# A transformer and state-space block: one channel block convolved inside its projection, B'C in a bank of its own, statistics at another place, residual as an affine step

## What was changed

The C channels' block (`OWN`) has its four taps multiplied into its projection weights (ScalarE, 128x128 each) and is projected by four products with the tokens shifted by 0 to 3, added up in PSUM; ScalarE takes Silu from PSUM straight into `xbc`. VectorE convolves the other three blocks. From chunk 5 on, B'C is written to bank 3. The statistics of finished tiles stand behind `mix` in the vector engine's step, one step later than before. The residual x plus layernorm(x), which was sixteen normalisations on VectorE and one addition of 128x2048 on GpSimd, is sixteen in-place multiply-adds on VectorE.

```diff
+        OWN = CONV - 1
+        units = [u for u in range(2 * BATCH * CONV) if u % CONV < OWN]
+
+        def units_done(h, b):
+
+            return OWN * (BATCH * h + b + 1)
...
+        def g_bank(i):
+
+            return bank[1 if i < OWN_G else 3]
...
@@ GpSimd @@
-                pool.wait_ge(m_xn, BATCH)
-                pool.wait_ge(m_un[2], 1)
-                pool.tensor_tensor(x[:], x[:], xn[:, :, 0:D], ALU.add).then_inc(m_res, 1)
...
-                    if i >= 7:
-                        tile_rstd(i - 7)
-                for i in range(TILES - 4, TILES):
+                    if i >= 8:
+                        tile_rstd(i - 8)
+                for i in range(TILES - 5, TILES):
...
@@ VectorE @@
                 dve.wait_ge(m_first, 1)
-                for b in range(BATCH):
-                    for i in range(b * BT, (b + 1) * BT):
-                        ins = dve.tensor_scalar(xn[:, i, 0:D], x[:, i, :], meanvar[:, i, 0:1], norms[:, 0, i:i + 1],
-                                                ALU.subtract, ALU.mult)
-                    ins.then_inc(m_xn, 1)
+                dve.scalar_tensor_tensor(shift_x[:], meanvar[:, :, 0], -1.0, norms[:, 0, :], ALU.mult, ALU.mult)
+                link(dve.tensor_scalar(norms[:, 0, :], norms[:, 0, :], 1.0, None, ALU.add))
+                dve.wait_ge(m_un[2], 1)
+                for i in range(TILES):
+                    ins = dve.tensor_scalar(x[:, i, :], x[:, i, :], norms[:, 0, i:i + 1], shift_x[:, i:i + 1], ALU.mult, ALU.add)
+                ins.then_inc(m_res, 1)
...
-                    convolve(u)
+                    if u in units:
+                        convolve(u)
...
-                    dve.tensor_tensor(cb[:, r, :], bank[1][:, 0:P], upto[:], ALU.mult).then_inc(m_gm, 1)
+                    dve.tensor_tensor(cb[:, r, :], g_bank(i)[:, 0:P], upto[:], ALU.mult).then_inc(m_gm, 1)
...
                                       ALU.mult).then_inc(m_M, 1)
+                    of_tiles(i)
...
+                def of_tiles(i):
+                    if 6 <= i:
+                        tile_stats(i - 6)
+                    if 7 <= i:
+                        tile_moments(i - 7)
+                    if 8 <= i:
+                        tile_variance(i - 8)
+                    if 10 <= i:
+                        tile_normalised(i - 10)
...
-                        for u in range(conv_by[i - 1] if i else 0, conv_by[i]):
-                            convolve(CONV * BATCH + u)
+                        if CONV * BATCH + i in units:
+                            convolve(CONV * BATCH + i)
+                    if i >= TILES:
+                        of_tiles(i)
                     if 1 <= i <= TILES:
                         chunk_b(i - 1)
                     if i >= 4:
                         chunk_d(i - 4)
                     if 3 <= i < TILES + 3:
                         chunk_c(i - 3)
-                    if 5 <= i:
-                        tile_stats(i - 5)
-                    if 6 <= i:
-                        tile_moments(i - 6)
-                    if 7 <= i:
-                        tile_variance(i - 7)
-                    if 9 <= i:
-                        tile_normalised(i - 9)
-                tile_stats(TILES - 1)
-                tile_moments(TILES - 2)
-                tile_variance(TILES - 3)
-                tile_moments(TILES - 1)
-                tile_variance(TILES - 2)
-                tile_variance(TILES - 1)
-                for i in range(TILES - 5, TILES):
-                    tile_normalised(i)
+                for i in range(TILES + 4, TILES + 10):
+                    if i - 6 < TILES:
+                        tile_stats(i - 6)
+                    if i - 7 < TILES:
+                        tile_moments(i - 7)
+                    if i - 8 < TILES:
+                        tile_variance(i - 8)
+                    tile_normalised(i - 10)
...
@@ ScalarE @@
+                for w in range(TAPS):
+                    ins = act.activation(fold_rows[:, w, :], win_rows[:, XC + OWN, :], ACT.Copy, scale=conv_w[:, OWN, w:w + 1])
+                ins.then_inc(m_fr, 1)
...
+                    elif j == 3:
+                        act.activation(foldT[:], bank[3].rearrange("p (w n) -> p w n", w=TAPS), ACT.Copy,
+                                       scale=norm_w[:, 0:1]).then_inc(m_wc, 1)
...
-                    if j < CONV:
+                    if j == OWN:
+                        act.activation(xbc[:, j, b * SEQ + h * HALF:b * SEQ + (h + 1) * HALF], src, ACT.Silu,
+                                       bias=conv_b[:, j:j + 1]).then_inc(m_fold, 1)
+                        act.wait_ge(m_fold, BATCH * h + b + 1)
+                        act.sem_inc(m_zc, 1)
+                    elif j < CONV:
...
-                        for u in range(CONV * BATCH + CONV * b, CONV * BATCH + CONV * (b + 1)):
+                        for u in range(CONV * BATCH + CONV * b, CONV * BATCH + CONV * b + OWN):
...
@@ TensorE @@
-                    pe.wait_ge(m_zc, len(projections))
+                    pe.wait_ge(m_gm, TILES)
...
+                pe.wait_ge(m_fr, 1)
+                for w in range(TAPS):
+                    ins = pe.transpose(bank[3][:, w * P:(w + 1) * P], fold_rows[:, w, :], ident[:])
+                ins.then_inc(m_wt, 1)
...
+                    if j == OWN:
+                        dst, first = bank[n % 4] if n < early else bank[3], b * SEQ + h * HALF
+                        for shift_by in range(TAPS):
+                            lost = shift_by if h == 0 else 0
+                            ins = pe.matmul(dst[:, lost:HALF], foldT[:, TAPS - 1 - shift_by, :],
+                                            xnT[:, first + lost - shift_by:first + HALF - shift_by],
+                                            start=(shift_by == 0), stop=(shift_by == TAPS - 1), skip_group_check=True)
+                        ins.then_inc(m_zx, 1)
+                        return
...
-                    pe.wait_ge(m_xbc, CONV * (b + 1) if c < BT // 2 else CONV * (BATCH + b + 1))
+                    pe.wait_ge(m_xbc, units_done(c // (BT // 2), b))
+                    pe.wait_ge(m_fold, BATCH * (c // (BT // 2)) + b + 1)
...
-                    past(pe, m_yb, i - 2)
-                    pe.matmul(bank[1][:, 0:P], xbc[:, XC, cols], xbc[:, XC + 1, cols], start=True, stop=True).then_inc(m_g, 1)
+                    if i < OWN_G:
+                        past(pe, m_yb, i - 2)
+                    elif i == OWN_G:
+                        pe.wait_ge(m_zc, len(projections))
+                    pe.matmul(g_bank(i)[:, 0:P], xbc[:, XC, cols], xbc[:, XC + 1, cols], start=True, stop=True).then_inc(m_g, 1)
...
-                        pe.wait_ge(m_gm, i + 1)
+                        if i < OWN_G:
+                            pe.wait_ge(m_gm, i + 1)
                         pe.wait_ge(m_st, i - 1)
+                        past(pe, m_yb, i - 2)
```

## The program it belongs to

```python
def block(x):                       # x: (2, 1024, 128) f32
    x = x + attention(layernorm(x), wq, wk, wv)        # 16 heads of 8, rope
    x = x + experts(layernorm(x))                      # top-1 of 8, capacity 320
    x = x + state_space(layernorm(x))                  # the stage of the change
    return x + experts(layernorm(x))

def state_space(x):
    u = x * rsqrt(mean(x * x) + eps) * norm_w
    z, xBC, dt = split(u @ in_proj_w.T, [256, 256 + 512])
    xBC = silu(causal_conv(xBC, conv_w, taps=4) + conv_b)   # per channel, 512 channels
    xs, B, C = split(xBC, [256, 384])                       # 128 each for B and C
    dt = softplus(dt + dt_bias); A = -exp(A_log)
    y = ssd(xs * dt, dt * A, B, C) + D * xs                 # 4 heads of 64, state 128
    y = rmsnorm(y * silu(z), gnorm_w)
    return x + y @ out_proj_w.T
```

## Baseline

| what | value |
|---|---|
| time, median of three (lowest, highest) | 790.31 us (789.9, 791.65) |
| the profiled execution's own time | 790.92 us |
| its span | 789.1 us |
| mean granted TensorE clock | 0.943 |
| busy in the span: TensorE, VectorE, ScalarE, GpSimd | 671.5, 586.3, 416.0, 204.1 us |
| first expert stage's results back, state-space stage begins | about 524.65 us |
| first chunk's transposes | 570.70 us |
| last chunk's B'C | 660.65 us |
| last tiles normalised | about 674.4 us |

### One profiled run, no edit

How to read it: one execution, slowest core, us unless ns; L and a number is a source line. 1 busy time by engine, 2 the same in 40 slices (tenths; PEclk the granted TensorE clock), 3 DMA queues, 4 the chain that set the end, 5 groups by cost and what they waited for, 6 DMA issues and landing times.

```text
span 789.1 us, 13810 instructions
## 1 busy us (share of the span) xinstructions
PE 671.5 (85%) x5321; PEld 363.2 (46%) x5321; DVE 586.3 (74%) x1105; ACT 416.0 (53%) x780; POOL 204.1 (26%) x242
## 2 busy tenths in 40 slices
PE   5398999999999999999968879918777798888991
PEld 3143333333333333333324657803246687366781
DVE  3689999999999998999426953348778877795332
ACT  1135988888888887888954112106645421421110
POOL 4334300000000000000110452443134575145152
PEclk9699999999999999999998999967699999999897
DMA  4220232222223366520000122020000000012314
GB/s 123 47 34 2 35 73 51 53 49 52 51 52 56 55 85 78 63 33 9 3 1 0 42 71 71 27 70 1 0 0 1 1 1 2 1 38 61 78 32 125
DMA packets 43000, 32.12 MB, mean 41 GB/s; under 512 B 10476, under 2 KB 38168, under 8 KB 42936
## 3 DMA queue, kind: packets, MB, share of 16 engines
q1 hardware_dynamic: 38360, 25.53, 18.3%
q0 software_dynamic: 2368, 4.41, 1.8%
q10 hardware_dynamic: 2208, 1.31, 0.6%
HBM read 12.74 MB, written 9.86 MB: 29 GB/s over the span
## 4 chain that ended last, share of the span: by engine, by line
PE 47%; DVE 23%; issue 9%; POOL 6%; DMA 6%; ACT 5%; SPq 3%; ACTq 0%; POOLq 0%; DVEq 0%
PE obank L1507 15%; PE ebank L1491 8%; PE mbank L1468 7%; DVE xbc L1041 5%; POOL y_dram L687 5%; DVE before L914 4%; PE tbank L1491 4%; DMA ks<-halves 3%; DVE before L912 2%; PE mbank L1652 2%; ACT probs L1244 2%; SPq L447 2%; DVE negmax L811 1%; DVE y_dx L1094 1%; ACT o_sb L1252 1%
## 5 line engine op out<-in xcount | busy, mean ns | idle before, releaser
L811 DVE TENSOR_REDUCE negmax<-mbank 128x2 f32<-128x1024 f32 x256 | 311.3, 1225 | 25.1 <-PE mbank L1468 23.3
L1244 ACT ACTIVATE probs<-ebank 128x512 f32<-128x512 f32 x325 | 185.6, 597 | 44.5 <-PE ebank L1491 19.6
L1507 PE MATMUL obank<-probs,values 128*32 128x256 f32 x2048 | 163.4, 391 | 7.1 <-ACT o_sb L1252 5.3
L1491 PE MATMUL ebank<-qs,ks 64*128 64x512 f32 x325 | 123.2, 496 | 0.5 <-DMA qs<-maxrows 0.3
L1468 PE MATMUL mbank<-ks,qs 62*128 62x512 f32 x512 | 108.1, 407 | 17.3 <-DMA ks<-halves 15.2
L1244 ACT ACTIVATE probs<-tbank 128x512 f32<-128x512 f32 x170 | 101.5, 597 | 12.1 <-PE ebank L1491 4.4
L1507 PEld LDWEIGHTS obank<-probs,values 128*32 128x32 f32 x2048 | 40.9, 108 | 95.8 <-issue 57.8
L1491 PE MATMUL tbank<-qs,ks 64*128 64x512 f32 x170 | 84.4, 496 | 0.0
L1491 PEld LDWEIGHTS ebank<-qs,ks 64*128 64x128 f32 x325 | 45.6, 183 | 61.4 <-ACT probs L1244 52.0
L1468 PEld LDWEIGHTS mbank<-ks,qs 62*128 62x128 f32 x512 | 50.3, 187 | 31.0 <-issue 15.9
L651 POOL TENSOR_TENSOR x<-x,att 128x128 f32<-128x128 f32 x16 | 7.3, 459 | 212.5 <-DVE att L833 212.5
(11 more groups left out here) (250 smaller groups left out, 978.5 us busy)
## 6 DMA issues: line engine op xcount, KB each, us to landing
w<-in_L_ffn_W_dram SPq DMA_DIRECT2D x16, 256.0 KB, 4.4
qs<-halves SPq DMA_DIRECT2D x62, 64.0 KB
ks<-halves SPq DMA_DIRECT2D x62, 64.0 KB
sorted_dram<-zeros SPq DMA_DIRECT2D x2, 1120.0 KB, 12.9
y_dram<-y_sb SPq DMA_DIRECT2D x8, 256.0 KB, 2.6
gathered<-y_dram SPq DMA_DIRECT2D x8, 256.0 KB, 3.7
sorted_x<-sorted_dram SPq DMA_DIRECT2D x14, 129.0 KB, 2.4
x<-in_L_attn_a_x_dram SPq DMA_DIRECT2D x2, 512.0 KB, 5.4
```

The lines of the kernel that those rows point to most:

```text
L811: dve.tensor_reduce(negmax[:, p % 2, :, h, i], mbank[:, max_item(m) % 2, :].rearrange("p (u n) -> p u n", u=2), AX.X, ALU.max, negate=True ...
L1244: act.activation(probs[:, s % PROB_RING, e % 2, e % 4 // 2 * HALF:(e % 4 // 2 + 1) * HALF], bank_of(item), ACT.Exp, scale=ATT_SCALE).then_ ...
L1491: pe.matmul(bank_of(item), ks[k, slot, i * P:(i + 1) * P], qs[k, slot, h * HALF:(h + 1) * HALF], start=True, stop=True).then_inc(s_efill, 1)
L1507: ins = pe.matmul(bank[6][q:q + VCOLS, first:first + HALF // 2], values_flat[:, v:v + VCOLS], probs[:, s % PROB_RING, u, h * HALF + first: ...
```

## Measured

Change in run time: -1.0%.

The kernel with the change takes 781.97 us (median of four, 781.14 to 785.01), against 790.16 us for the kernel before in the same runs (789.9 to 791.65): ratio 0.9900, 95% interval 0.9871 to 0.9929. That is 8.2 us less, faster by 1.0%. The profiled execution of the change took 785.01 us, the slowest of its four, with a span of 782.8 us, so its trace shows 6.3 us of the 8.2 (the kernel before: 789.1).

The account below looks back on a forecast made before the run. The prediction took VectorE to bound the first half and busy TensorE to limit gains in the last chunks. Terms -5.5 +1 -3.8 +0.5, about -8 us, gave 782.5 us, range 777.5 to 787.5.

Parts of the forecast that it names:

- Two convolution units less in the first half, 4.5 us: First half of the state-space stage: two of eight convolution units, three taps of about 0.76 us each, leave VectorE: 4.5 us.
- The GpSimd addition off the first convolution operation, 2.9 us: Start of the convolutions: the first tap took 3.65 us instead of 0.76 during GpSimd's addition; moving that saves some 2.9 us.
- 5.5 of these 7.4 us left when the chunks begin: Before the first chunk: four-product projections, 0.86 us per product at full clock, granted clock 0.71, leave 5.5 of 7.4 us.
- The first eight steps of the chunks, net +1 us: Stretch of 50.12 us: step 7 gains, step 3 gives its gain to TensorE, step 1 loses; net about +1 us.
- the four products of the first folded projection lengthen step 1: Step 1 of the chunks: folded products hold TensorE 2.6 us more, so this step loses.
- two table loads of 1.28 us, about 2.6 us, on the path: Second-half folded products: their Silu stands between exponentials, so the scalar engine reloads a table, 1.28 us, about twice on the path.
- The gain of step 7, put at 2.2 us: Step 7 of the chunks: a convolution unit leaves the vector engine, gaining about 2.2 us.
- 0.4 us in each of the last eight steps, 3.5 to 4 us with one activation less: Last eight chunks: B'C's bank wait goes, 0.4 us each; with one activation less and moved statistics, about 3.5 to 4 us.
- The later statistics cost 0.5 us at the end: End of the stage: the last statistics, now later, cost some 0.5 us.

## Looking back

### Why the prediction came true in its total, and where its steps missed

The forecast was 782.5 us and the kernel took 781.97, against 790.16 before. The total is nearly right, the sum behind it less so: the traced stage fell by 6.85 us, where the terms add up to 7.8, and errors in the terms partly cancel. The main cause of the gain is that the change takes work and waits off what set the pace in two stretches. First, VectorE, 25.7 us busy of 26.9 us in the first convolutions, lost two of eight units and the GpSimd addition that ran over its first operation: this stretch fell from 26.88 to 19.52 us. Second, B'C no longer waits for VectorE's read of a bank it shared, and the step of the last chunks fell from 4.94 to 4.43 us, 3.10 us in six steps; with B'C alone put back into the shared bank 2.57 of these were lost again. Against this the stretch from the last Silu to the first chunk grew by 1.61 us, and the first nine steps of the chunks, in which the second halves' folded products stand, by 2.50 us. A step is taken from VectorE's read of one chunk's B'C to its read of the next; step n begins with chunk n.

- **Two convolution units less in the first half, 4.5 us.** Right. With no channel block folded the first stretch took 23.99 us against 19.52, so 4.47 us.
- **The GpSimd addition off the first convolution operation, 2.9 us.** Right in mechanism: 3.65 us became 0.76, and with the addition put back it was 3.54 again, with the addition running from 541.24 to 545.41 us. The stretch then grew by 2.78 us, of which 1.67 were left when the chunks began. The Trainium skill ("SBUF — State Buffer", section "SBUF: two separate sides") says that GpSimd and VectorE share one pair of ports as an exclusive lock, which a VectorE instruction with two SBUF inputs needs against a GpSimd instruction that reads SBUF, and that the second comer waits out the whole instruction. The trace agrees (the tap reads `before_conv` and `xbc`): VectorE's operation, opened at 542.43, ended at 545.97 us, 0.56 us after the addition.
- **5.5 of these 7.4 us left when the chunks begin.** The sum was right, 5.75 us (7.36 less 1.61), the reason was not. The prediction had the folded products run long at a low clock. They ran at the full one: the granted clock of the stretch was 1.00, where it had been 0.71. What cost time stood behind the convolutions. The last gate projection began 1.26 us after the last Silu had (561.55 and 560.29 us), after a pause of 1.11 us for the scalar engine; the granted clock of this stretch was 0.72, and the projection took 1.60 us where 0.86 is its length at full clock. In the kernel before it had begun 0.99 us ahead of the last Silu. With the GpSimd addition put back it again began 1.26 us after the last Silu, but the stretch ran at a clock of 1.00 and took 4.91 us instead of 6.02, so about 1.1 of the 1.61 us are low clock. The kernel with nothing folded needed 4.43 us there.
- **The first eight steps of the chunks, net +1 us.** Too small: +2.11 us (53.89 to 56.00). The prediction had the four products of the first folded projection lengthen step 1; that step stayed at 5.70 us, though TensorE's busy time in it rose from 3.43 to 5.70 us. Steps 2 and 3 grew by 1.42 and 2.32 us. The prediction put two table loads of 1.28 us, about 2.6 us, on the path. With the folded outputs of the second halves copied without Silu, so that no table is loaded for them, step 2 fell by 1.20 us and step 4 by 0.65, while step 3 did not fall: there TensorE was the path, held 3.45 us by four products. In step 4 another gain hid the load, as B'C of chunk 5 no longer waits for the shared bank: the step took 6.65 us before, 6.58 with the change, 5.93 with neither that wait nor the load, and 7.61 with both (at a clock of 0.93). The Trainium skill ("ScalarE: Activation LUTs", section "What ACT_TABLE_LOAD costs") gives about 1283 ns for a load, which is the trace's 1.28 us; it adds about 1380 ns of drain for each switch, and there the trace differs, as the exponential began 1.29 us after the load did (578.88 and 580.17 us). The gain of step 7, put at 2.2 us, was 1.28 in the profiled execution; with the statistics put back the same step took 4.09 us instead of 5.70, the granted clock being 1.00 instead of 0.70. So 1.6 us are a spell of low clock, not the work. The kernel before had such a spell in step 7 too (0.76), but a convolution unit stood there and VectorE was the path: two kernels that keep the unit took 6.65 us at a clock of 1.00 and 6.64 at 0.74. With the fold kept to the first halves the first nine steps took 58.89 us instead of 61.56: in the traces the second-half fold is a loss of 2.7 us, and about 1 us with step 7 at full clock.
- **0.4 us in each of the last eight steps, 3.5 to 4 us with one activation less.** The mechanism was right: with B'C put back in the shared bank the step was 4.86 us and the wait was there again. Its size was not, and not in the way the reasoning ran. The prediction took TensorE's busy time, 23.33 of 24.68 us in five steps, for what is left when the wait is gone; that leaves 0.27 us a step, less than the 0.4 it then used. Measured were 0.51, since the busy time itself fell from 4.67 to 4.43 us a step, and was 4.67 again with the shared bank: busy records stretch with the wait too, those of B'C from a mean of 275 to 311 ns, which is a part of the 0.24 us. In the first of these steps, step 8, the missing activation did give its 0.5 us: from the start of the Silu's table load to the next read of B'C it took 5.67 us before and 5.17 with the change. But the load began 0.39 us after the step did, where it had begun 0.50 before it, so the step itself grew from 5.17 to 5.56 us. Steps 8 to 14 together gave 2.71 us. With the change TensorE is busy in all of the 26.58 us of the last six, so a wait taken from another engine has nothing more to give there.
- **The later statistics cost 0.5 us at the end.** Wrong in sign: the end fell from 13.29 to 12.79 us, and with the statistics put back it was 13.26. The chains of before and after show it (start us, length us) between the gated output `yg` of chunk 14 and `y_before`:

```profile
663.78 0.39 DVE yg L1100
...
664.38 0.14 DVE ysum L1105
664.53 0.20 DVE stats L1119
...
664.85 0.25 DVE xn L1134
665.10 0.34 DVE y_before L1076
```

```profile
657.13 0.34 DVE yg L1125
657.47 0.24 DVE x L1138
657.73 0.15 DVE ysum L1130
657.88 0.34 DVE y_before L1091
```

From `yg` to `y_before` it was 1.32 us and is 0.75. While TensorE has work for the whole step this order is worth nothing; when the chunks run out VectorE's chain is the path, and it shows.

The terms were -5.5, +1, -3.8 and +0.5 us; the trace has -5.75, +2.11, -2.71 and -0.50. So the first eight steps and the last ones each came out 1.1 us worse than forecast, the end 1.0 and the start of the chunks 0.25 us better, and the errors partly cancel. That the forecast lies only 0.5 us from the median is in part luck. The profiled executions show 6.85 us in the stage, of which 0.55 are lost again outside it; the timed medians differ by 8.2, and the executions of one kernel by more than the 1.4 us between. The times of the single experiments do not add up either: undone one by one, residual, bank, statistics and fold gave medians 4.7, 4.5, 3.75 and 1.8 us higher, with the traced stage 3.4 and 2.7 us longer, 0.8 us shorter and 1.8 us longer. Why the statistics put back cost 3.75 us in the median, and nothing in the traced stage, stays open. The shares of the parts are known from one trace of each kernel only.

### What to carry to other kernels

Find the engine that never waits in a stretch and take work from it there; the same fold on a stretch where TensorE and the scalar engine also carry the chunks brings little or costs. Where a program guards PSUM by bank, two products in one bank share their readers' waits: in an in-order queue such a wait stands ahead of all that follows, and a free bank removes it until the engine is busy throughout, here at 4.43 us a step. How much that gives is not read from the idle time alone, as busy records also stretch with a wait. A function that needs another table cost 1.85 us in two places here, so it would be worth gathering it with others of its table, which was not tried. Small bookkeeping operations can stand where their engine waits for another; this shortened the end of the pipeline by about 0.5 us in the traces and the steps before it not at all.

### What was not expected of the hardware

- Four products in place of one kept TensorE's granted clock at 1.00 (2.4 GHz) through the first convolutions. Without them TensorE was busy 0.17 us of 2.00 and 0.36 of 2.00 between 550 and 554 us, and from 554 to 564 us the granted clock was 0.50 to 0.51 (1.2 GHz). It cost nothing there, since VectorE was the path: the stretch was longer by the two units of convolution, 4.47 us, and no more.
- The same step of the chunks, with the same TensorE records, took 4.09 us at a clock of 1.00 and 5.70 at 0.70. Such spells fell in different steps in the traces: in step 3 with the residual on GpSimd (10.30 us, clock 0.83) and with the outputs copied (10.09, clock 0.86), in step 7 with the change. Where TensorE is the path one spell is worth 1.4 to 1.6 us, as much as most parts of this change. Where a convolution unit kept VectorE the path it cost nothing, as step 7 shows with nothing folded and with only the first halves folded (the columns are those of the windows above, the clock is the third number from the end). Why the spells fall where they do no run here shows.

```profile
614.01:620.66 6.65, 4.57 (x37) 4.07 (x37) 6.54 (x17) 1.07 (x5) 3.60 (x5) 1.00 0.00 0
609.69:616.33 6.64, 6.23 (x37) 5.47 (x37) 6.54 (x16) 1.07 (x5) 3.59 (x5) 0.74 0.00 0
```
